# Two expert layers: token tiles turned by a transposing DMA instead of by TensorE and a ScalarE copy

**Trace summary.** How to read it: one execution, slowest core, us unless ns; L and a number is a source line. 1 busy time by engine, 2 the same in 40 slices (tenths; PEclk the granted TensorE clock), 3 DMA queues, 4 the chain that set the end, 5 groups by cost and what they waited for, 6 DMA issues and landing times.

```text
span 1628.9 us, 31021 instructions
## 1 busy us (share of the span) xinstructions
PE 1017.4 (62%) x7248; PEld 687.2 (42%) x7249; DVE 977.8 (60%) x1940; ACT 789.6 (48%) x1493; POOL 1058.6 (65%) x1061
## 2 busy tenths in 40 slices
PE   6685343110267777736955512208999999999975
PEld 1343232010144334415544411205777777777754
DVE  5667756630154444436755525506888888888865
ACT  2231222130265555530222213408999999999960
POOL 5000777777577777775247777874777777777774
PEclk9897556555565555558955555558999999999998
DMA  4000000310122222206000042111111111111108
GB/s 88 4 0 0 23 25 26 72 47 26 37 72 65 64 65 62 61 24 159 0 15 27 26 105 75 33 34 39 56 54 55 56 50 55 57 55 57 57 16 237
DMA packets 125554, 84.73 MB, mean 52 GB/s; under 512 B 50812, under 2 KB 110342, under 8 KB 125504
## 3 DMA queue, kind: packets, MB, share of 16 engines
q1 hardware_dynamic: 98320, 57.71, 13.7%
q0 software_dynamic: 26944, 25.97, 5.2%
q10 hardware_dynamic: 240, 0.44, 0.1%
HBM read 37.32 MB, written 33.33 MB: 43 GB/s over the span
## 4 chain that ended last, share of the span: by engine, by line
PE 39%; POOL 32%; issue 16%; DVE 5%; DMA 4%; SPq 2%; ACT 1%; POOLq 0%; DVEq 0%; ACTq 0%
POOL rows_ffn L516 25%; PE bank L804 18%; PE bank L820 9%; POOL y_ffn L539 7%; PE bank L678 5%; DMA y_ffn<-A,DIS 2%; SPq L444 1%; PE bank L793 1%; DMA B<-y_ffn 1%; PE bank L875 1%; PE bank L597 1%; PE bank L603 1%; PE bank L648 1%; PE bank L640 1%; PE bank L611 1%
## 5 line engine op out<-in xcount | busy, mean ns | idle before, releaser
L516 POOL DMA_INDIRECT rows_ffn<-ROWS,IDX x392 | 407.3, 1039 | 289.0 <-DVE IDX L1414 167.7
L539 POOL DMA_INDIRECT y_ffn<-A,DIS x450 | 446.2, 992 | 151.7 <-issue 114.8
L804 PE MATMUL bank<-XS,WSTK 128*114 128x512 f16 (+2 forms) x1796 | 462.2, 387 | 54.9 <-DVE A L1556 46.1
L1556 DVE SCALAR_TENSOR_TENSOR A<-bank,FB,A 114x512 f32<-114x512 f32 (+2 forms) x449 | 306.2, 682 | 201.5 <-ACT A L1066 104.1
L1066 ACT ACTIVATE A<-bank,FB 114x512 f32<-114x512 f32 (+2 forms) x449 | 284.4, 633 | 41.4 <-issue 15.4
L820 PE MATMUL bank<-FB,A 114*128 114x128 f16 (+2 forms) x3140 | 273.2, 230 | 6.1 <-DVE A L1545 4.9
L1074 ACT ACTIVATE A<-A 114x512 f16<-114x512 f32 (+2 forms) x449 | 256.3, 571 | 36.8 <-DVE A L1556 36.4
L804 PEld LDWEIGHTS bank<-XS,WSTK 128*114 (+2 forms) x1796 | 208.3, 126 | 147.8 <-issue 83.7
L820 PEld LDWEIGHTS bank<-FB,A 114*128 114x128 f16 (+2 forms) x3140 | 217.8, 102 | 76.2 <-issue 17.8
L211 DVE TENSOR_TENSOR A<-A 128x256 f16<-128x256 f32 (+2 forms) x337 | 202.3, 600 | 21.5 <-ACT A L1074 21.1
L793 PE MATMUL bank<-ident,RINS 128*128 128x128 f16 x450 | 63.7, 254 | 183.2 <-DMA RINS<-rows_ffn 150.5
(11 more groups left out here) (221 smaller groups left out, 1164.7 us busy)
## 6 DMA issues: line engine op xcount, KB each, us to landing
FB<-RES SPq DMA_DIRECT2D x56, 198.5 KB
RINS<-rows_ffn SPq DMA_DIRECT2D x113, 65.0 KB
RINS<-rows_ffn SPq DMA_DIRECT2D x56, 130.0 KB
y_ffn<-A,DIS POOLq DMA_INDIRECT x450, 2.2
rows_ffn<-ROWS,IDX POOLq DMA_INDIRECT x392, 2.2
A<-y_ffn SPq DMA_DIRECT2D x10, 512.0 KB, 7.3
B<-y_ffn SPq DMA_DIRECT2D x10, 512.0 KB, 7.2
FB<-RES SPq DMA_DIRECT2D x113, 33.5 KB
```

The source lines that it names most:

```text
L516: pool.indirect_dma_start(scr[t], bass.IndirectOffsetOnAxis(ap=IDX[:, k, n:n + 1], axis=0), ROWS[:, n, :], None).then_inc(sem(f"{t}_dispat ...
L539: pool.indirect_dma_start(ybuf[t], bass.IndirectOffsetOnAxis(ap=DI[t][v][:, q:q + 1], axis=0), YG[t][v][:, q, :], None, bounds_check=TOPK ...
L804: m = pe.matmul(ps[1 + 2 * w + parity(u, k)][0:l.sizes[k], 0:l.S], WSTK[:, bass.ds(e * l.stk + ((w * l.K + k) * 2 + part) * l.R, l.sizes[k])],
L1556: dve.scalar_tensor_tensor(HID[c % RING][0:r, 0:l.S], ps[3 + b][0:r, 0:l.S], RB[t][v][0:r, l.K * C + l.K + k:l.K * C + l.K + k + 1], SIL[b ...
```

**Old kernel.**

- median of three runs: 1630.3 us
- span of the profiled execution: 1628.9 us
- busy: PE, PEld, DVE, ACT, POOL: 62%, 42%, 60%, 48%, 65%
- up matmuls (L804): 1796, 462.2 us
- down matmuls (L820): 3140, 273.2 us
- turning matmuls (L793): 450, 63.7 us
- token copies (L1058, ACT): 169, 76.9 us
- scatter of results (L539, POOL): 450, 446.2 us

**Computes.**

```python
x = x + L0_conv(ln_c(x))            # two binary 3x3 convolutions with three batch norms
t = tokens(x)                       # 16*28*28 = 12,544 tokens of 64 channels
t = t + L0_ffn(ln_t(t))             # 16 experts, hidden 128, the best 2 of each token, gated
x = x + L1_conv(ln_c(x))            # one binary 3x3 convolution
t = tokens(x)
t = t + L1_ffn(ln_t(t))             # 8 experts, hidden 682, the best 2 of each token, gated
# each expert: y = (silu(x @ w1) * (x @ w2)) @ w3
```

**Change tried.** The rows are no longer loaded as they lie. A transposing DMA of SyncE reads the f16 part of the rows and writes it, channels on partitions, into a token buffer; these are a ring as deep as that of the loads (before: two). A second small DMA fetches the id word of each row. Three DMAs now count on the semaphore of a load (48 in place of 32). `front`, `tokens` and their two PSUM banks are gone, and the up matmuls wait for the load itself.

```diff
-        XS = [sb(f"XS{u}", [P, SMAX], F16) for u in range(2)]
+        XST = sb("XST", [P, max(l.ring * l.S for l in LAYERS)], F16)
+        XS = {l.tag: [XST[:, v * l.S:(v + 1) * l.S] for v in range(l.ring)] for l in LAYERS}
...
+                tokens_v = scr[t].bitcast(F16)
+                ids_v = scr[t].rearrange("(i q p) w -> i p q w", p=P, q=l.QS)
...
                 def load_rows(place, v):
-                    sp.dma_start(RIN[t][v], rows_v[bass.ds(place, 1), :, :, :].rearrange("i p q w -> (i p) q w"))\
+                    sp.dma_start_transpose(XS[t][v].rearrange("p (o s) -> p o s", o=1),
+                                           tokens_v[bass.ds(place * l.S, l.S), 0:2 * C]).then_inc(sem(f"{t}_loaded{v}"), 16)
+                    sp.dma_start(IDW[t][v], ids_v[bass.ds(place, 1), :, :, C:C + 1].rearrange("i p q w -> (i p) (q w)"), allow_slow_non_contiguous=True)\
                         .then_inc(sem(f"{t}_loaded{v}"), 16)
...
-                    sp.wait_ge(sem("front_done"), tile_event(l, i - l.ring + 1))
...
-                def front(i, v):
-
-                    u = v % 2
-                    pe.wait_ge(sem(f"{t}_loaded{v}"), loads(l, i, v))
-                    after(pe, "tokens", tile_event(l, i - 1))
-                    for q in range(l.QS):
-                        m = pe.transpose(XT[u][:, q * P:(q + 1) * P], RIN[t][v][:, q, 0:C].bitcast(F16), ident16[:, :])
-                    m.then_inc(sem("front_done"), 1)
...
                     if k == 0:
-                        pe.wait_ge(sem("tokens"), tile_event(l, i + 1))
+                        pe.wait_ge(sem(f"{t}_loaded{v}"), loads(l, i, v))
...
-                def tokens(i, u):
-
-                    act.wait_ge(sem("front_done"), tile_event(l, i + 1))
-                    after(act, "up1", chunk_event(l, (i - 1) * l.K))
-                    act.activation(XS[u][:, 0:l.S], XT[u][:, 0:l.S], ACT.Copy).then_inc(sem("tokens"), 1)
...
-                    dve.tensor_scalar(DI[t][v], RIN[t][v][:, :, C:C + 1].rearrange("p q o -> p (q o)"), -1.0,
-                                      float(TRASH), ALU.mult, ALU.add).then_inc(sem("route_taken"), 1)
+                    dve.tensor_scalar(DI[t][v], IDW[t][v], -1.0, float(TRASH), ALU.mult, ALU.add).then_inc(sem("route_taken"), 1)
```

More of the change, by code:

```diff
@@ L61, in __init__ @@
         self.pool_lows = pool_lows
-        self.lead = 2 if self.K == 1 else 1
         self.out_lag = max(lag, self.K) if pool_lows else lag
@@ L133, in program @@
         ZROW = sb("ZROW", [P, EMAX], I32)
-        RINS = sb("RINS", [P, max(l.ring * l.QS * WORDS for l in LAYERS)], I32)
-        RIN = {l.tag: [RINS[:, v * l.QS * WORDS:(v + 1) * l.QS * WORDS].rearrange("p (q w) -> p q w", w=WORDS)
-                       for v in range(l.ring)] for l in LAYERS}
+        NMX = max(2 * l.E * l.K for l in LAYERS)
+        MAXES = sb("MAXES", [P, 2 * NMX])
+        IDS = sb("IDS", [P, max(l.ring * l.QS for l in LAYERS)], I32)
+        IDW = {l.tag: [IDS[:, v * l.QS:(v + 1) * l.QS] for v in range(l.ring)] for l in LAYERS}
         RB = {l.tag: [FB[:, v * l.res:(v + 1) * l.res] for v in range(l.ring)] for l in LAYERS}
-        XS = [sb(f"XS{u}", [P, SMAX], F16) for u in range(2)]
+        XST = sb("XST", [P, max(l.ring * l.S for l in LAYERS)], F16)
+        XS = {l.tag: [XST[:, v * l.S:(v + 1) * l.S] for v in range(l.ring)] for l in LAYERS}
         SLOTS = max(l.ring * l.QS for l in LAYERS)
@@ L141, in program @@
         DI = {l.tag: [DIS[:, v * l.QS:(v + 1) * l.QS] for v in range(l.ring)] for l in LAYERS}
-        NMX = max(2 * l.E * l.K for l in LAYERS)
-        WMX, WSC = (RINS[:, k * NMX:(k + 1) * NMX].bitcast(F32) for k in range(2))
+        WMX, WSC = (MAXES[:, k * NMX:(k + 1) * NMX] for k in range(2))
         SIL = [A[:, u * SMAX:(u + 1) * SMAX] for u in range(2)]
@@ L174, in program @@
         ps = [ctx.enter_context(nc.psum_tensor(f"bank{i}", [P, 512], F32)) for i in range(8)]
-        XT = [ps[0][:, :].bitcast(F16), ps[7][:, :].bitcast(F16)]
         scr = {l.tag: nc.dram_tensor("rows_" + l.tag, [l.rows, WORDS], I32, kind="Internal").ap() for l in LAYERS}
@@ L227, in loads @@
         def loads(l, i, v):
-            return 32 * (i // l.ring + 1) if isinstance(i, int) else (i - v) * (32 // l.ring) + 32
+            return 48 * (i // l.ring + 1) if isinstance(i, int) else (i - v) * (48 // l.ring) + 48
         def behind(l, i, v, k, n):
@@ L395, in _ @@
                     .then_inc(sem(t + "_padded"), 16)
-                rows_v = scr[t].rearrange("(i p q) w -> i p q w", p=P, q=l.QS)
+                tokens_v = scr[t].bitcast(F16)
+                ids_v = scr[t].rearrange("(i q p) w -> i p q w", p=P, q=l.QS)
                 def find(i):
@@ L805, in up @@
                                           WSTK[:, bass.ds(e * l.stk + ((w * l.K + k) * 2 + part) * l.R, l.sizes[k])],
-                                          XS[u][:, 0:l.S], start=(part == 0), stop=(part == 1))
+                                          XS[t][v], start=(part == 0), stop=(part == 1))
                         m.then_inc(sem(f"up{w}"), 1)
@@ L834, in tile @@
                             upcoming = expert(i + 1)
-                        if k == 0 and not (isinstance(i, int) and i + l.lead >= l.tiles):
-                            front(i + l.lead, (v + l.lead) % l.ring)
                         late = behind(l, i, v, k, l.lag)
@@ L848, in experts @@
                 pe.wait_ge(sem("ffn_res_ready"), nth(l))
-                for v in range(l.lead):
-                    front(v, v)
                 some_tiles(0, l.ring)
@@ L1087, in tile @@
                         silu(i, v, k)
-                        if k == 0 and not (isinstance(i, int) and i + l.lead >= l.tiles):
-                            tokens(i + l.lead, (v + l.lead) % 2)
                         late = behind(l, i, v, k, 1)
@@ L1095, in tile @@
                             output(*late)
-                for v in range(l.lead):
-                    tokens(v, v)
                 for v in range(l.ring):
```

**Estimate beforehand.** The prediction took GpSimd's scatters, at 2.57 us per tile, to bound the first expert layer and TensorE the second. No gain in the first and 56 x 0.22 = 12 us in the second gave 1630.3 - 12 = 1618 us, range 1606 to 1662.

**After the run.** Change in run time: +4.7%.

The kernel is slower: 1706.41 us (median of four runs, 1705.42 to 1709.59) against 1631.21 us before (median of four), a ratio of 1.0467 (95% interval 1.0452 to 1.0482), or 75 us. The profiled execution's span is 1703.7 us, against 1628.9 us before.

A forecast was written before the change was run, and what follows sets the result against it.

The forecast's parts named there:

- the sentence on the first layer: First expert layer: nothing removed lies on the path of GpSimd, the limit at 2.57 us per tile, so no gain.
- The stated way to the other side: First layer: transposing DMA and single words need 3.0 us per tile, adding 49 us, about 1667 us; chance of slower 0.30.
- The second layer: Second expert layer: TensorE is the limit and loses 0.22 us of turning matmuls on each of 56 tiles, 12 us gained.

**Why the prediction was wrong.**

**What decided it: SyncE's issue time in the first layer.** The change made that layer's loads, which SyncE issues one after the other, longer than the layer's pace. Before, SyncE's turn for one tile held 2.11 us of work, under the 2.57 us in which GpSimd scatters a tile's results; afterwards a turn typically takes 3.41 us, 3.46 us on the mean. The transposing DMA takes 1.13 us to issue where the plain one took 0.35 us (0.78 us more), the separate DMA for the ids adds 0.60 us from its start to the next one's, and the wait for the turned rows, which fell away, gives back 0.07 us (2.11 + 0.78 + 0.60 - 0.07 = 3.42 us, against 3.41 us). The layer has 113 tiles, of which 105 are loaded in this steady turn. By the means, 3.46 us after and 2.58 us before, that is 105 x 0.88 = 92 us; the first layer's end moved by 87.8 us, with the first scatter 2.5 us earlier than before. That it is SyncE's time and not the traffic was shown from both sides. With two more reads of a register value per tile on SyncE, and nothing else of the change, the old kernel went from 1630.0 to 1702.1 us. With the ids' DMA issued by ScalarE instead of SyncE, all bytes kept, the new kernel went from 1706.4 to 1638.9 us; and in the new kernel a transposing DMA lands at most 2.5 us after its issue begins, wherever the trace gives the time, so nothing piles up behind it. The Trainium skill, "DMA: Bandwidth & Descriptors", section "Issuing engines are not separate DMA queues", says that starting DMAs from several engines saves only the sequencer time of starting them, usually small beside the DMA. That it saves this time the runs bear out; but taking the ids' 0.60 us per tile off SyncE, small beside the 1.8 us from the issue of such a DMA to its landing, brought 67.5 us over 105 tiles.

**The step that failed** was the sentence on the first layer, that nothing removed lies on GpSimd's path and so no gain is to be expected. The missing gain was right; but it weighed only what is removed against GpSimd's path and not what is added against SyncE's turn. The prediction counted the DMA engines' share (0.25 of the time) and never added up the engine that issues, so it put the added issue time at nothing, where it made each turn 1.3 us longer. The trace before had no price for the transposing DMA, but it had what was needed: from 500 to 700 us 67 of SyncE's 78 loads waited, 35.5 us together, so 0.46 us of slack per tile:

```profile
SPq L416 <- DVE A L1545: 35.5, 67, 0.8
```

One more plain DMA, at the 0.54 us that pass from the issue of the rows to that of the weights, would already have used that up; the ids took 0.60 us.

**The stated way to the other side** had the right layer and the wrong cause. It let the transposing DMA and the single words take the DMA engines an assumed 3.0 us per tile, and came to 1667 us, above the upper end of the prediction's own range of 1606 to 1662 us. The DMA engines stayed at 0.24 of the time and the turn was 3.41 us, so the measured 1706 us lay outside that range too.

**The second layer was right.** The four turning matmuls of a tile cost 0.22 us of TensorE's chain each time, 56 tiles, 12 us. Measured: 12.9 us less from the first layer's end to the last scatter, and with the change made in the second layer alone 1619.4 us, 10.6 us faster than before. The gain lies in the tiles themselves: from the first to the last scatter of this layer it was 462.5 us before and 449.7 us after. A tile there takes some 8 us, and SyncE is through with its issues in a part of that:

```profile
1399.37 1.15 SPq L402 DMA_TRANSPOSE XST<-rows_ffn  x1
1401.35 0.51 SPq L408 DMA_DIRECT2D FB<-RES  x1
1407.43 1.15 SPq L402 DMA_TRANSPOSE XST<-rows_ffn  x1
```

ScalarE's copies, 76.9 us of busy time, were worth nothing that shows beside this, as TensorE was the limit before and after.

**What to carry to other kernels.**

Before work is moved from a compute engine to DMA, add up the turn of the engine that issues: each DMA's issue, the reads of addresses and the waits, against the pace of the stage; issuing does not count as busy time, so only the issue rows and the chain show it. A removal is worth its time on the limiting engine of each stage, so a change that is good where tiles are long (8 us) can be bad where they are short (2.6 us), and may be made in one stage alone. Where a single issuing engine is full, another one with room can take part of the issues.

**What the runs showed of the hardware that was not expected.**

The issue of a transposing DMA hardly depends on its size here: 1.13 us for 256 rows, and in the second layer 1.15 us for 512 rows, as the operations on the token buffers from 1180 us on show (min, median and max in ns):

```profile
L402 SPq DMA_TRANSPOSE XST<-rows_ffn x56: 1127/1154/1271, 1189.9 to 1627.6; - x56
```

So per row the tile that is twice as long pays about half as much.

What is slower about the transposing DMA here is its issue. From 560 to 640 us, the transposing DMA of the kernel after and the plain load of the same rows in the kernel with the two extra reads (number, KB where given, median us from the start of the issue to landing):

```profile
XST<-rows_ffn SPq DMA_TRANSPOSE x24, 2.5
RINS<-rows_ffn SPq DMA_DIRECT2D x24, 65.0 KB, 1.8
```

Behind the issue that leaves 2.5 - 1.13 = 1.4 us for the transposing one and 1.8 - 0.35 = 1.45 us for the plain one. The Trainium skill, "Advanced Engine Details and Errata", section "X-Bar Transpose (TRN2)", says that transposing DMAs are as fast as regular ones. For the time behind the issue this trace agrees; for the issue, 1.13 us against 0.35 us, it does not, and that decided.

A read of one word into a SyncE register costs 0.56 us in all, its range check included, more than the issue of a plain load of 65 KB (0.35 us).
